# Packing the split queries of an attention kernel in nine transfers per unit in place of six, part of them issued earlier

### Which function is being tuned?

```python
q = _heads(lin(hidden_states, Wq), HEADS)
k = _heads(lin(enc, Wk), HEADS)
v = _heads(lin(enc, Wv), HEADS)
kv = _heads(lin(vip, Wk_vip), HEADS)
vv = _heads(lin(vip, Wv_vip), HEADS)
out = _sdpa(q, k, v).transpose(0, 2, 1, 3).reshape(b, sq, d)
vip_out = _sdpa(q, kv, vv).transpose(0, 2, 1, 3).reshape(b, sq, d)
return lin(out, Wo) + VIP_SCALE * lin(vip_out, Wo_vip) + residual
```

### What was edited?

The high packs of each unit are cut in two: slots 1 to 4 (chunks 0 to 3) are packed as soon as those four chunks are split, ahead of the first copy of heads, and slot 0 (chunk 4) after it, in three small transfers; the three low packs follow, whole as before. A unit has nine pack transfers where it had six, with the same bytes in all.

```diff
--- before.py
+++ after.py
@@ -257,7 +257,7 @@
         SMALLS = 5
         KPACKS = 2 * PARTS + 3 + 1
         LOADS = 2
-        PACKS = 2 * PARTS
+        PACKS = 3 * PARTS
         LOROW = PAIRED * HD
         MAXES = 2
         JOBS = CHUNKS * BLK
@@ -325,17 +325,34 @@
                     sp.dma_start(words(q_pack[row:row + HD, b, HEADS - 1, :]),
                                  words(src[PARTS * HD:PARTS * HD + LASTR, 1:CHUNKS, :])).then_inc(last_packed[b], 16)
 
-            def pack(j, b, a):
-
-                u = BATCHES * j + b
-                if a == 0:
-                    sp.wait_ge(qhi_rdy, CHUNKS * (u + 1))
-                    sp.wait_ge(qlo_rdy, CHUNKS * (u + 1))
-                high, low = (words(q[a * HD:(a + 1) * HD]).rearrange("p c n -> p (c n)") for q in (q_hi, q_lo))
+            def pack_high(j, b, a, slots):
+
+                heads = slice(a * CHUNKS + slots.start, a * CHUNKS + slots.stop)
+                n = (slots.stop - slots.start) * TOK
+                high = words(q_hi[a * HD:(a + 1) * HD, slots]).rearrange("p c n -> p (c n)")
+                sp.dma_start(words(q_pack[0:LOROW, b, heads, :]).rearrange("p h n -> p (h n)"),
+                             high[:, None, :].to_broadcast([HD, PAIRED, n])).then_inc(packed[b], 16)
+
+            def pack_low(j, b, a):
+
                 heads = slice(a * CHUNKS, (a + 1) * CHUNKS)
-                sp.dma_start(words(q_pack[0:LOROW, b, heads, :]).rearrange("p h n -> p (h n)"),
-                             high[:, None, :].to_broadcast([HD, PAIRED, CHUNKS * TOK])).then_inc(packed[b], 16)
-                sp.dma_start(words(q_pack[LOROW:MAXROW, b, heads, :]).rearrange("p h n -> p (h n)"), low).then_inc(packed[b], 16)
+                sp.dma_start(words(q_pack[LOROW:MAXROW, b, heads, :]).rearrange("p h n -> p (h n)"),
+                             words(q_lo[a * HD:(a + 1) * HD]).rearrange("p c n -> p (c n)")).then_inc(packed[b], 16)
+
+            def pack_first(j, b):
+
+                for a in range(PARTS):
+                    pack_high(j, b, a, slice(1, CHUNKS))
+
+            def pack_rest(j, b):
+
+                u = BATCHES * j + b
+                sp.wait_ge(qhi_rdy, CHUNKS * (u + 1))
+                for a in range(PARTS):
+                    pack_high(j, b, a, slice(0, 1))
+                sp.wait_ge(qlo_rdy, CHUNKS * (u + 1))
+                for a in range(PARTS):
+                    pack_low(j, b, a)
 
             def bring_max(j, b):
 
@@ -406,10 +423,10 @@
                     load_residual(*last_unit(j, b))
                 if more:
                     pack_last(nj, nb)
+                    pack_first(nj, nb)
                 bring_heads(j, b, 0)
                 if more:
-                    for a in range(PARTS):
-                        pack(nj, nb, a)
+                    pack_rest(nj, nb)
                     bring_max(nj, nb)
                 if not more:
                     bring_early_sums()
@@ -470,8 +487,8 @@
             sp.wait_ge(khi_rdy, 1)
             pack_keys(0)
             pack_last(0, 0)
-            for part in range(PARTS):
-                pack(0, 0, part)
+            pack_first(0, 0)
+            pack_rest(0, 0)
             bring_max(0, 0)
             pack_keys(1)
             sp.wait_ge(pick_rdy, 1)
```

More of the change, by code:

```diff
@@ L326, in pack_last @@
                                  words(src[PARTS * HD:PARTS * HD + LASTR, 1:CHUNKS, :])).then_inc(last_packed[b], 16)
-            def pack(j, b, a):
-                u = BATCHES * j + b
-                if a == 0:
-                    sp.wait_ge(qhi_rdy, CHUNKS * (u + 1))
-                    sp.wait_ge(qlo_rdy, CHUNKS * (u + 1))
-                high, low = (words(q[a * HD:(a + 1) * HD]).rearrange("p c n -> p (c n)") for q in (q_hi, q_lo))
-                heads = slice(a * CHUNKS, (a + 1) * CHUNKS)
-                sp.dma_start(words(q_pack[0:LOROW, b, heads, :]).rearrange("p h n -> p (h n)"),
-                             high[:, None, :].to_broadcast([HD, PAIRED, CHUNKS * TOK])).then_inc(packed[b], 16)
-                sp.dma_start(words(q_pack[LOROW:MAXROW, b, heads, :]).rearrange("p h n -> p (h n)"), low).then_inc(packed[b], 16)
+            def pack_high(j, b, a, slots):
[5 more added lines that the diff above has]
+            def pack_low(j, b, a):
+                heads = slice(a * CHUNKS, (a + 1) * CHUNKS)
+                sp.dma_start(words(q_pack[LOROW:MAXROW, b, heads, :]).rearrange("p h n -> p (h n)"),
[4 more added lines that the diff above has]
+            def pack_rest(j, b):
+                u = BATCHES * j + b
+                sp.wait_ge(qhi_rdy, CHUNKS * (u + 1))
[4 more added lines that the diff above has]
+                    pack_low(j, b, a)
             def bring_max(j, b):
```

### What does the profiler show before the change?

The page is one execution under the profiler, slowest core; times in us unless marked ns, Lnnn a source line. Parts: engine busy times, 40 slices in busy tenths (PEclk is TensorE's granted clock), DMA queues, the critical chain, the costliest instruction groups (busy, mean ns, idle before and its releaser), DMA issues.

```text
span 521.4 us, 10966 instructions
## 1 busy us (share of the span) xinstructions
PE 489.3 (94%) x3460; PEld 449.2 (86%) x3460; DVE 355.7 (68%) x746; ACT 291.8 (56%) x586; POOL 289.1 (55%) x249
## 2 busy tenths in 40 slices
PE   6899978999999999999999999999999999998797
PEld 5485666999999999999989999999999999997687
DVE  0454357877777685959586867777685959586773
ACT  0412375847566574838483838565665738483730
POOL 2452394756657392928383756657392928372520
PEclk9979999999999999999999999999999999999599
DMA  8985265456565656555565656565556565545323
GB/s 253 364 276 137 74 202 139 125 156 179 145 190 145 168 150 164 142 152 162 134 187 141 176 151 177 149 182 142 156 167 162 145 150 156 152 132 140 110 49 136
DMA packets 34827, 83.65 MB, mean 160 GB/s; under 512 B 4875, under 2 KB 20975, under 8 KB 34039
## 3 DMA queue, kind: packets, MB, share of 16 engines
q1 hardware_dynamic: 34806, 83.40, 57.5%
HBM read 30.68 MB, written 9.44 MB: 77 GB/s over the span
## 4 chain that ended last, share of the span: by engine, by line
PE 73%; DMA 8%; DVE 7%; issue 3%; ACT 3%; SPq 3%; POOL 2%; DVEq 0%; ACTq 0%; POOLq 0%
PE q_bank L521 23%; PE o_bank L671 20%; PE v_bank L581 9%; PE q_bank L540 6%; PE s_bank L569 5%; DMA q_pack<-rows 4%; DVE o_raw L1194 3%; PE o_bank L605 2%; DMA o_all<-o_raw 2%; PE v_bank L796 2%; ACT q_hi L1000 1%; SPq L344 1%; PE q_bank L788 1%; DVE neg_max L1181 1%; PE s_bank L810 1%
## 5 line engine op out<-in xcount | busy, mean ns | idle before, releaser
L891 POOL TENSOR_TENSOR p_lo<-p_raw,p_hi 128x512 fp32r<-128x512 f32 x128 | 167.3, 1312 | 171.4 <-ACT p_hi L1015 167.7
L521 PE MATMUL q_bank<-x_hi,wq_hi 128*117 128x256 f32 (+1 forms) x400 | 114.8, 289 | 2.6 <-DVE wq_lo L1388 2.5
L1194 DVE TENSOR_TENSOR o_raw<-v_bank,o_raw 36x512 f32<-36x512 f32 x128 | 87.4, 692 | 34.2 <-ACT o_raw L1024 31.7
L521 PE MATMUL q_bank<-x_hi,wq_lo 128*117 128x256 f32 (+1 forms) x400 | 110.1, 284 | 0.0
L1024 ACT COPY o_raw<-v_bank 46x512 f32<-46x512 f32 x128 | 72.6, 579 | 59.3 <-PE v_bank L581 59.1
L1181 DVE TENSOR_REDUCE neg_max<-q_bank 128x3 f32<-128x360 f32 (+1 forms) x160 | 88.8, 555 | 8.3 <-PE q_bank L540 6.0
L671 PE MATMUL o_bank<-wo_hi,ot_hi 128*128 128x288 f32 x300 | 90.8, 303 | 0.0
L521 PE MATMUL q_bank<-x_lo,wq_hi 128*117 128x256 f32 (+1 forms) x320 | 90.8, 284 | 0.0
L1014 ACT ACTIVATE p_raw<-s_bank 128x512 f32<-128x512 f32 x128 | 76.8, 600 | 19.9 <-PE s_bank L569 12.4
L671 PE MATMUL o_bank<-wo_lo,ot_hi 128*128 128x288 f32 x300 | 86.9, 296 | 0.0
L581 PE MATMUL v_bank<-p_hi,v_st 128*100 128x256 f32 x256 | 70.1, 295 | 10.0 <-DVE o_raw L1194 5.6
(11 more groups left out here) (154 smaller groups left out, 883.1 us busy)
## 6 DMA issues: line engine op xcount, KB each, us to landing
q_pack<-q_hi SPq DMA_DIRECT2D x48, 360.0 KB
x_raw<-in_xt SPq DMA_DIRECT2D x16, 640.0 KB, 6.8
resid<-in_x SPq DMA_DIRECT2D x16, 576.0 KB, 4.4
q_pack<-q_lo SPq DMA_DIRECT2D x48, 180.0 KB
out<-resid SPq DMA_DIRECT2D x15, 576.0 KB, 5.5
o_all<-o_raw SPq DMA_DIRECT2D x64, 128.0 KB, 2.6
o_all<-o_raw SPq DMA_DIRECT2D x48, 64.0 KB
raw_a<-in_wk SPq DMA_DIRECT2D x4, 288.0 KB, 4.6
```

The source lines that it names most:

```text
L521: mm = pe.matmul(bank[0:m, 0:TOK], w[0:k, kk, at:at + m], x[0:k, kk, :], start=(n == 0), stop=(n == len(terms) - 1))
L891: nc.gpsimd.tensor_tensor(p_lo[:, k % RING], p_raw[:, k % RING], p_hi[:, k % RING], ALU.subtract).then_inc(plo_rdy, 1)
L1194: nc.vector.tensor_tensor(o_raw[0:HD, 2 * k:2 * k + 2, :], v_bank[k % 2][LO_AT:VC], o_raw[0:HD, 2 * k:2 * k + 2, :], ALU.add).then_inc(add ...
```

### How fast was the old version?

| | us |
|---|---|
| median of 3 runs | 522.61 (522.27 to 524.43) |
| profiled execution | 523.21, span 521.4 |
| TensorE busy | 489.3 (94%) |
| VectorE busy | 355.7 (68%) |
| ScalarE busy | 291.8 (56%) |
| GpSimd busy | 289.1 (55%) |
| DMA queue 1, share of 16 engines | 57.5% |

### Faster or slower?

New time over old: 1.0133, so slower.

The changed kernel took 528.98 us (527.38 to 531.97, 4 runs) against 523.52 us (522.27 to 524.72, 4 runs) of the kernel before: a ratio of 1.0133, 95% interval 1.0077 to 1.0189. It is slower by 1.3%. The profiled execution took 529.39 us with a span of 527.6 us, 6.2 us more than before. The granted clock was 0.984, against 0.980, so the clock is no part of it.

The account below looks back on a forecast made before the run. The prediction took TensorE's own work as the bound. Added issues of some 2.4 us, against 0.8 us of earlier start and overlapped waiting, moved the landing -0.8 to +1 us; mostly hidden, +1 us in sum: 523.5 us, between 518.5 and 531 us.

Parts of the forecast that it names:

- What bounds the kernel there: At a unit's first scores: TensorE's own work bounds; its idle waits, 4.1 us, are about all quicker packing can give back.
- The added issues: On SyncE ahead of the maxima: three more issues, some 2.4 us, partly overlapped; maxima issued between unchanged and 1 us later.
- The landing: Maxima's transfers: landing 6.13 us after issue looks set by the data ahead; it moves by -0.8 to +1 us.
- The early start: Ahead of the first copy of heads: four fifths of the high data set off earlier, by about 0.8 us.
- way to a gain: At the first scores: early bytes drain in the old gap, maxima land 0.8 us sooner, waits go; 518.5 us.
- The last step: Over 15 units: with much of the landing's shift hidden by TensorE's queued work, the sum is +1 us, 523.5 us.
- way to a clear loss: SyncE's order: copies of heads behind the maxima move too, one on the chain; 0.7 us in 15 units, 533 us.

### Why the prediction named the mechanism and missed the size

**The main cause.** Three more transfers per unit made SyncE late for the transfers of the maxima, on which TensorE's first scores of the unit wait. In the unit whose issues were compared, the time from the last head's issues to the end of the packs grew by 1.58 us (8.64 to 10.22 us), and SyncE had had 0.58 us to spare there. So the maxima went out 1.0 us later behind TensorE's turn of them (1.48 us against 0.46 us, means of thirteen units). About 0.6 us of that came back between their issue and the scores, and 0.4 us per unit stayed. TensorE's waits at the first scores rose from 4.1 to 9.5 us, which is 5.4 of the 6.2 us that the span grew by. With the first copy of heads moved behind the maxima, so that one issue fewer stood ahead of them, the changed kernel took 519.72 us in place of 528.98 us (ratio to the kernel before 0.9959 in place of 1.0133), with every packet of the change still there; the same move in the kernel before did not shorten it (1.0036, 0.9997 to 1.0075). And three transfers of one row of 1 KB per unit, added to the kernel before with next to no data, took it to 547.21 us. These three runs show the cause.

**What bounds the kernel there.** The prediction said that TensorE's own work does and that a quicker packing could give back 4.1 us at most. That held. With the six packs merely put in the new order the waits at the first scores shrank to 1.0 us, and the kernel took 518.30 us against 522.27 us, 4.0 us or 0.5% less.

**The added issues.** The prediction put them at about 2.4 us for three, part of it hidden in the stalls of other issues, and the maxima 0 to 1 us later. Measured in one unit: the three small high packs took 2.76 us, and SyncE's stretch ahead of the maxima grew by 1.58 us, so part of it was indeed hidden. The maxima went out 1.0 us later. That is right, at the far end of what was said.

**The landing.** The maxima's landing was said to be set by the data ahead and to move by -0.8 to +1 us. It moved by +0.43 us (7.19 to 7.62 us behind the turn), inside that. The reason given is only half of it: from the first issue to the landing the time also held the maxima's own issues, which took 2.37 us for both before the change and 1.37 us after it in the unit compared.

**The early start.** The prediction counted 0.8 us for four fifths of the high data setting off sooner, and its way to a gain, 518.5 us, rested on that. With the early start undone and the split kept the kernel took 527.11 us, and the changed kernel beside it 527.63 us. The 0.8 us bought nothing, because SyncE still had the same ten issues ahead of the maxima and was the last to be ready.

**The step that failed.** The last step took the small shifts of issue and landing, called much of them hidden by TensorE's queued work, and put the sum over 15 units at +1 us, or 0.07 us per unit. Almost nothing was hidden. The waits of the kernel before already showed TensorE idle at this place in 10 of 16 units, so in these its queued work was used up, and a delay passes on: of the 0.43 us by which the landing moved, 0.38 us reached the scores, and a unit repeats every 28.21 us in place of 27.86 us (0.35 us more, means of thirteen periods), which over 15 units is 5.3 us. The sum should have been the shift of the landing times the units. A shift of 0.4 us lay within what the prediction allowed for (-0.8 to +1 us); it makes 6 us, not 1, and about 529 us.

**The range.** The 528.98 us lie inside the stated 518.5 to 531 us, near the upper end, and the prediction gave 0.38 to slower and 0.42 to within 0.5%. No term of its sum reaches that time, and the one way to a clear loss that it named is another one, as follows. That the range held is its width, and not the sum.

**The way to a clear loss.** The prediction gave 533 us for the copies of heads moving behind the maxima. They did move, but the wait that grew is that of the scores; TensorE's waits on the values' sums, made by VectorE, went from 5.6 to 6.8 us only.

**What the change has of good in it.** It also groups the packs, all high ones ahead of the low ones. That order alone is worth 0.5%; the split takes about 1.5% back (1.0101 against 0.9946 in the same order). The Trainium skill, DMA: Bandwidth & Descriptors, section Issuing engines are not separate DMA queues, says that issuing from several engines saves only the sequencer's time to initiate, usually small beside the transfer. Small it is here too, 0.66 us beside a landing 5.58 us after the issue; but some ten such times in a row ahead of the maxima were longer than SyncE had, and so they delayed them. Whether issuing part of the packs from another engine would pay was not tried.

### What carries over to other kernels?

Where one engine issues all transfers in a fixed order, ask how long it stands ready before the transfer on which the critical engine waits; here it was 0.58 us, and a split that added 1.58 us of issue time was paid for in nearly every unit. Where the critical engine already waits at a place in most repetitions, count a delay there in full and multiply it by the repetitions. Before a transfer is split, try its order alone, and where the issuing engine is late, move issues that nobody awaits soon behind the one that is awaited; where it was not late, the same move gave nothing.

### What was not expected of the hardware?

- A transfer of one row of 1 KB took 0.56 to 0.72 us of SyncE, where a pack of 360 KB took 0.84 us and a copy of heads 0.59 us when nothing held them. The bytes hardly mattered for these issues.
- The tiny transfers also made other issues longer: the six packs of a unit took 9.22 us with them and 7.49 us without them in the unit compared. Three per unit cost 25 us in all (547.21 against 522.27 us).
- The transfers of the maxima carry 32 KB each, into two rows, and the last had landed 5.0 to 5.5 us after the second began to be issued (means of thirteen units) in all kernels but one, although the data ahead of them differed in order and in packets. With the three tiny transfers, where they were issued 3.1 us later than in the kernel before, it was 4.1 us.
